# Graph layer and mixture of experts: weight load, residual rows and last tiles rearranged

## What was changed

SyncE asks for W1 as soon as the two experts are known, without the wait for the last stores, in four quarters (expert 0) and two halves (expert 1), then W2, and for the x1 rows after that. The residual rows are made by ScalarE inside the spans. The high part of the second expert's W2 is made by VectorE. The bias matmul moves into the first span's hidden blocks. The last block's transpose gets a bank of its own, and the dummy matmuls change in place and number. The last tiles are finished in three parts by two scalar_tensor_tensor operations per tile on VectorE. ScalarE's loop over the spans is unrolled.

```diff
-HALVES = 2
-W2_AFTER = (3, 5)
+PIECES = ((0, 0, 1), (0, 1, 2), (0, 2, 3), (0, 3, 4), (1, 0, 2), (1, 2, 4))
+EARLY_PIECES = 4
+PIECE_AFTER = (1, 2)
+W2_AFTER = 4
+W2_LOW_AFTER = (5, 7)
+BIAS_AFTER = 1
+RES_AFTER = 2
+FIRST_SUM_AFTER = (4, 6, 7)
-BUSY = (6, 22, 14)
+BUSY = (8, 22, 3)
-    LAST = ((1, 0, SPAN_TILES), (0, SPAN_TILES, SPAN_TILES + 1))
+    LAST = ((1, 0, 0, SPAN_TILES - 1), (1, 0, SPAN_TILES - 1, SPAN_TILES), (0, SPAN_TILES, SPAN_TILES, SPAN_TILES + 1))
...
+        def ps_turn(q):
+            return ps_adj[0] if q == blocks - 1 else ps_t
...
             def fetch_weights():
                 sp.wait_ge(route_v, ROUTE_TOP)
+                for n, (e, lo, hi) in enumerate(PIECES):
+                    if which[e] is None:
+                        which[e] = sp.value_load(top_i[0:1, e:e + 1], min_val=0, max_val=experts - 1)
+                    at = slice(lo * P, hi * P)
+                    sp.dma_start(w1_raw[:, e, :, at], w1[bass.ds(which[e], 1), :, at].rearrange(
+                        "a (k p) f -> p (a k) f", p=P)).then_inc(w1_in[n], 16)
-                fetch_x1(0)
-                fetch_x1(1)
...
                 pass_blocks([e[2] for e in ends], True)
+                fetch_weights()
                 all_stored()
-                fetch_weights()
...
+            fetch_x1(0)
+            fetch_x1(1)
             for q in range(2, spans + 1):
...
+                def make_res(q, b):
+                    if q >= 2:
+                        act.wait_ge(o_made, SPAN_TILES * (q - 1))
+                    act.wait_ge(x1_in[q], 32)
+                    for t in range(SPAN_TILES * q, min(SPAN_TILES * (q + 1), blocks)):
+                        r = act.activation(res[0:BLK, b, t - SPAN_TILES * q, :], x_sb[0:BLK, t, :], ACT.Identity,
+                                           bias=z_shift[0:BLK, t:t + 1], scale=z_rstd[0:BLK, t:t + 1])
+                    r.then_inc(res_made, 1)
...
+                for n in range(EARLY_PIECES):
+                    high_w1(n)
+                for m in range(HB):
+                    gelu_block(0, 0, m, SPAN, None)
+                    if m in PIECE_AFTER:
+                        high_w1(EARLY_PIECES + PIECE_AFTER.index(m))
+                    if m == W2_AFTER:
+                        act.wait_ge(w2_in[0], 16)
+                        act.activation(w2_h[:, 0, :, :], w2_raw[:, 0, :, :], ACT.Copy,
+                                       scale=top_wb[:, 0:1]).then_inc(w2_high, 1)
+                for q in range(1, spans + 1):
+                    b, cols = q % 2, SPAN if q < spans else PAD
+                    for m in range(HB):
+                        gelu_block(q, b, m, cols, SPAN_TILES * (q - 1) if q >= 2 else None)
+                        if m == RES_AFTER:
+                            make_res(0 if q == 1 else q, 0 if q == 1 else b)
+                        if q == 1 and m == TILE_AFTER[1]:
+                            make_res(1, 1)
...
             def turn_z(q):
                 pe.wait_ge(z_made, q + 1)
-                if q >= 1:
+                if 1 <= q < blocks - 1:
                     pe.wait_ge(z_low, q)
...
+                    if m == BIAS_AFTER:
+                        pe.wait_ge(route_v, ROUTE_BIAS - 1)
+                        pe.matmul(ps_bias[:, 0:dim], dense_b[:, :], b2_sb[:, :], start=True, stop=True).then_inc(route_p, 1)
...
+                    if s == steps + 1:
+                        stay_busy(BUSY[0])
                     for q, _ in ended(s - 2):
-                        if s >= steps:
-                            stay_busy(BUSY[0])
                         turn_z(q)
...
+                for n in range(EARLY_PIECES):
                     low_w1(n)
-                make_res(0, 0)
-                make_res(1, 1)
                 for m in range(HB):
                     low_block(0, 0, m, SPAN)
+                    if m in PIECE_AFTER:
+                        low_w1(EARLY_PIECES + PIECE_AFTER.index(m))
+                    if m == BIAS_AFTER + 2:
+                        dve.wait_ge(route_p, 4)
+                        dve.tensor_copy(bias_b[:, :], ps_bias[:, 0:dim]).then_inc(route_v, 1)
+                    if m == W2_LOW_AFTER[0]:
+                        low_w2(0)
+                    if m == W2_LOW_AFTER[1]:
+                        high_w2(1)
+                        low_w2(1)
...
+                def last_part(n):
+                    b, first, lo, hi = LAST[n]
...
+                    for j in range(lo, hi):
+                        o = o_t[0:BLK, b, j - first, :]
+                        g = dve.scalar_tensor_tensor(out=o, in0=o, scalar=last_mv[0:BLK, j, 0:1], in1=gb[0:BLK, 0:dim],
+                                                     op0=ALU.subtract, op1=ALU.mult)
+                    g.then_inc(last_scaled, 1)
                     dve.wait_ge(last_rooted, n + 1)
                     dve.reciprocal(last_rstd[0:BLK, lo:hi], last_dev[0:BLK, lo:hi]).then_inc(last_scaled, 1)
+                    dve.wait_ge(last_scaled, 2 * n + 2)
+                    for j in range(lo, hi):
+                        y = y_out[0:BLK, 1, j, :] if b == 1 else y_last[0:BLK, :]
+                        made = dve.scalar_tensor_tensor(out=y, in0=o_t[0:BLK, b, j - first, :],
+                                                        scalar=last_rstd[0:BLK, j:j + 1],
+                                                        in1=x_sb[0:BLK, blocks - SPAN_TILES - 1 + j, :],
+                                                        op0=ALU.mult, op1=ALU.add)
+                    made.then_inc(last_made, 1)
...
+                last_part(0)
+                sum_tile(spans - 1, 1, SPAN_TILES - 1)
+                last_part(1)
+                sum_tile(spans, 0, 0)
+                last_part(2)
```

More of the change, by code:

```diff
@@ L161, in gnn_moe @@
         last_rstd = sb("last_rstd", [P, SPAN_TILES + 1])
-        last_shift = sb("last_shift", [P, SPAN_TILES + 1])
         with ExitStack() as early_ctx:
@@ L285, in gnn_moe @@
         ps_r = ps_t
+        ps_bias = ps_d[1]
+        def ps_turn(q):
+            return ps_adj[0] if q == blocks - 1 else ps_t
         heads_in, gw_in, small_in, router_in = (sem(n) for n in ("heads_in", "gw_in", "small_in", "router_in"))
@@ L336, in gnn_moe @@
             "gen_load", "gen_gather", "gen_key", "gen_rel", "gen_hot", "gen_mm", "gen_add", "gen_done"))
-        w1_in = [sem(f"w1_in{n}") for n in range(2 * HALVES)]
+        w1_in = [sem(f"w1_in{n}") for n in range(len(PIECES))]
         w2_in = [sem("w2_in0"), sem("w2_in1")]
@@ L355, in gnn_moe @@
         y_gamma, y_made = sem("y_gamma"), sem("y_made")
-        last_stat, last_rooted, last_scaled, last_normed = (sem(n) for n in (
-            "last_stat", "last_rooted", "last_scaled", "last_normed"))
-        last_gamma, last_made = sem("last_gamma"), sem("last_made")
+        last_stat, last_rooted, last_scaled, last_made = (sem(n) for n in (
+            "last_stat", "last_rooted", "last_scaled", "last_made"))
         stored = [sem("stored0"), sem("stored1")]
@@ L453, in fetch_weights @@
                 sp.wait_ge(route_v, ROUTE_TOP)
[L454 to L459, removed]
-                fetch_x1(0)
-                fetch_x1(1)
+                which = [None, None]
+                for n, (e, lo, hi) in enumerate(PIECES):
[4 more added lines that the diff above has]
+                        "a (k p) f -> p (a k) f", p=P)).then_inc(w1_in[n], 16)
                 for e in range(2):
@@ L497, in _ @@
             store(spans - 2, 0)
[L498 to L502, removed]
+            for n, (b, first, lo, hi) in enumerate(LAST):
+                sp.wait_ge(last_made, n + 1)
+                for r, t in row_parts:
+                    if b == 1:
+                        to = out[bass.ds(ROWS * (spans - 1), ROWS), :].rearrange("(t p) d -> p t d", p=BLK)
+                        sp.dma_start(to[r:t, lo:hi, :], y_out[r:t, 1, lo:hi, :]).then_inc(stored[1], 16)
+                    else:
+                        sp.dma_start(out[spans * ROWS + r:spans * ROWS + t, :], y_last[r:t, :]).then_inc(stored[0], 16)
             sp.wait_ge(stored[0], 32 * (spans // 2 + 1))
-            sp.wait_ge(stored[1], 32 * (spans // 2))
+            sp.wait_ge(stored[1], 32 * (spans // 2 + 1))
         @block.gpsimd
@@ L777, in high_z @@
                 for k in range(KD):
-                    a = act.activation(z_ring[:, q % Z_RING, 0, k, :], ps_t[:, PAD * k:PAD * k + PAD], ACT.Copy,
+                    a = act.activation(z_ring[:, q % Z_RING, 0, k, :], ps_turn(q)[:, PAD * k:PAD * k + PAD], ACT.Copy,
                                        accum_out=z_sums[:, k, q:q + 1])
@@ L797, in feed_forward, with high_w1 @@
             def feed_forward():
-                for n in range(2 * HALVES):
-                    e, at = n // HALVES, slice(n % HALVES * hidden // HALVES, (n % HALVES + 1) * hidden // HALVES)
+                def high_w1(n):
+                    e, at = PIECES[n][0], slice(PIECES[n][1] * P, PIECES[n][2] * P)
```

(102 more changed lines are left out.)

## The program it belongs to

```python
# x: (3125, 256); 50000 edges sorted by dst; 8 experts, D 256, F 512, top 2
def reference(...):
    n = layernorm(x)
    x = x + segment_sum(n[src] * w[:, None], dst) @ gnn_w
    z = layernorm(x)
    logits = mean(z, axis=0) @ Wr + br              # one routing for all rows
    r = softmax(logits)
    r = softmax(r * where(load > capacity, capacity / load, 1))
    top_w, top_i = top_k(r, 2); top_w = softmax(top_w)
    h = gelu(z @ W1[e] + b1[e]); y = h @ W2[e] + b2[e]
    out = sum over the two experts of top_w * y
    return x + layernorm(out + z) * gamma + beta
```

## Baseline

| | before |
|---|---|
| median of 3 runs | 510.22 us |
| profiled execution: time, span | 510.1 us, 507.9 us |
| PE busy | 469.2 us (92%) |
| DVE busy | 378.0 us (74%) |
| ACT busy | 294.2 us (58%) |
| POOL busy | 304.3 us (60%) |
| chain that ended last | PE 75%, DVE 11%, ACT 6%, DMA 4%, issue 3% |
| granted clock, mean | 0.978 |
| granted clock, 360 to 370 us | 0.70 |

### Profiler output for the unedited kernel

The page is one execution under the profiler, slowest core; times in us unless marked ns, Lnnn a source line. Parts: engine busy times, 40 slices in busy tenths (PEclk is TensorE's granted clock), DMA queues, the critical chain, the costliest instruction groups (busy, mean ns, idle before and its releaser), DMA issues.

```text
span 507.9 us, 10185 instructions
## 1 busy us (share of the span) xinstructions
PE 469.2 (92%) x3597; PEld 455.5 (90%) x3597; DVE 378.0 (74%) x996; ACT 294.2 (58%) x811; POOL 304.3 (60%) x293
## 2 busy tenths in 40 slices
PE   5896699999999999999999999878799999999993
PEld 4785599999999999999999998877799999999992
DVE  7976857878787778678777784056937888998875
ACT  3597756666676666667577573054845554555442
POOL 5786667777777777777777777402303623662342
PEclk9998899999999999999999999999799999999997
DMA  6887746878778787878787887759990101110112
GB/s 163 231 303 223 215 145 193 273 219 272 235 239 246 250 253 228 245 240 256 218 262 219 265 252 236 233 184 271 277 258 2 32 0 32 32 31 1 32 33 75
DMA packets 45303, 93.61 MB, mean 184 GB/s; under 512 B 6057, under 2 KB 27760, under 8 KB 45248
## 3 DMA queue, kind: packets, MB, share of 16 engines
q0 software_dynamic: 17296, 54.84, 36.1%
q1 hardware_dynamic: 27952, 38.07, 24.9%
HBM read 73.63 MB, written 19.25 MB: 183 GB/s over the span
## 4 chain that ended last, share of the span: by engine, by line
PE 75%; DVE 11%; ACT 6%; DMA 4%; issue 3%; SPq 1%; POOL 0%; DVEq 0%; ACTq 0%; PEldq 0%; POOLq 0%
PE ps_d L950 19%; PE ps_s L965 12%; PE ps_adj L939 12%; PE ps_adj L1019 10%; PE ps_d L1035 7%; PE ps_s L1035 7%; PE ps_t L1019 4%; ACT lo_hot L731 3%; PE ps_adj L907 2%; DMA raw<-table,s_idx 1%; DMA seg_i<-in_dst_dram,h_idx 1%; PE ps_t L977 1%; DMA x_sb<-x_rows 1%; DVE lo_bf L1217 1%; DVE win_wgt L1250 1%
## 5 line engine op out<-in xcount | busy, mean ns | idle before, releaser
L611 POOL DMA_INDIRECT raw<-table,s_idx x204 | 210.5, 1032 | 69.2 <-issue 44.5
L950 PE MATMUL ps_d<-y_rows,adj 125*125 125x256 f32 x975 | 138.8, 290 | 1.4 <-DVE adj L1229 1.4
L950 PEld LDWEIGHTS ps_d<-y_rows,adj 125*125 125x125 f32 x975 | 122.5, 188 | 1.6 <-DVE adj L1229 1.6
L731 ACT ACTIVATE lo_hot<-lo_bf,d_raw 128x125 f32<-128x125 bf16 x325 | 106.9, 400 | 28.0 <-DVE lo_bf L1217 27.8
L939 PE MATMUL ps_adj<-pair_hot,lo_hot 128*125 128x125 f32 x650 | 88.6, 278 | 8.2 <-ACT lo_hot L731 4.6
L965 PE MATMUL ps_s<-raw,win_wgt 128*125 128x256 f32 x612 | 90.2, 284 | 2.9 <-PE ps_s L965 1.5
L939 PEld LDWEIGHTS ps_adj<-pair_hot,lo_hot 128*125 128x125 f32 x650 | 80.6, 193 | 10.3 <-ACT lo_hot L731 5.9
L965 PEld LDWEIGHTS ps_s<-raw,win_wgt 128*125 128x125 f32 x612 | 79.9, 187 | 4.7 <-issue 2.9
L757 ACT CAST adj<-ps_adj 125x500 fp32r<-125x500 f32 (+1 forms) x91 | 53.3, 586 | 50.3 <-PE ps_adj L939 49.9
L1229 DVE TENSOR_TENSOR adj<-ps_adj,adj 125x500 fp32r<-125x500 f32 (+1 forms) x91 | 56.4, 620 | 25.7 <-ACT adj L757 25.3
L1382 DVE TENSOR_TENSOR h_l<-h_x,h_h 128x378 fp32r<-128x378 f32 (+1 forms) x72 | 53.5, 747 | 19.0 <-ACT h_x L815 18.3
(11 more groups left out here) (220 smaller groups left out, 681.5 us busy)
## 6 DMA issues: line engine op xcount, KB each, us to landing
z_cols<-z_ring SPq DMA_DIRECT2D x25, 252.0 KB, 5.1
zt<-z_cols SPq DMA_DIRECT2D x8, 756.0 KB, 12.7
table<-y_rows SPq DMA_DIRECT2D x4, 1120.0 KB
raw<-table,s_idx POOLq DMA_INDIRECT x204, 4.6
x_ring<-in_x_dram SPq DMA_DIRECT2D x25, 125.0 KB
x_rows<-x_ring SPq DMA_DIRECT2D x25, 125.0 KB
x_sb<-x_rows SPq DMA_DIRECT2D x8, 336.0 KB
out_dram<-y_out SPq DMA_DIRECT2D x8, 336.0 KB
```

What stands on the lines that cost most here:

```text
L611: pool.indirect_dma_start(out=raw[:, c % RING, :, :].rearrange("p h d -> p (h d)").bitcast(F32), out_offset=None, in_=table, in_offset=bas ...
L731: a = act.activation(lo_hot[:, u % 3, t, :], lo_bf[:, u % 3, :, t], ACT.Copy, scale=d_wgt[:, at:at + 1])
L950: mm = pe.matmul(ps_d[i % 2][0:BLK, 0:dim], adj[0:BLK, i % 2, a, b, 0:BLK], y_rows[0:BLK, b, y, :], start=(b == 0 and n == 0), stop=(b == ...
```

## A guess before measuring

Bound first by a serial chain (layer norm, routing, weight load and split), then TensorE, then VectorE and the last store. 510.2 - 8.5 - 0.8 = 500.9; predicted 501.0 us, range 498.0 to 505.5.

## On the chip

New time over old: 0.9893, so faster.

The changed kernel took 504.94 us (median of five runs, 500.61 to 505.8) against 509.5 us (five runs, 508.8 to 511.31): a ratio of 0.9893, 95% interval 0.9862 to 0.9923. The median lies in the range of 498.0 to 505.5 us, 3.9 us above the 501.0 that was forecast. The gain is 4.6 us; the forecast's sum had 9.3 (8.5 and 0.8).

A forecast was written before the change was run, and what follows sets the result against it.

The forecast's parts named there:

- the forecast's sum: Whole kernel: 510.2 us less 8.5 at the first second-layer tile and 0.8 at the end gives 500.9 us.
- The start: Routing to first expert matmul: weights asked for early, in quarters, bring that matmul to about 344.0 us, 3.7 earlier.
- The first second-layer tile: Start of the second layer: the old stall goes, bias matmul (0.7) moves in; tile starts about 8.5 us earlier.
- two weight passes: Before the first second-layer tile: two VectorE passes over the second weights, near 1.27 us each, end about 358.5.
- the old stall: Between first expert matmul and first second-layer tile: stall behind residual rows awaiting their load, then low clock; goes after the change.
- The end: Last tiles: three already normed and two scaling operations instead of a ScalarE round trip save about 0.8 us.
- The rival: Before the first tile TensorE idles some 2 us, clock stays low a whole span: costs 10 us, gives 511; slower 0.02.

## Looking back

### Why the prediction was right, and where it was not

**The main cause of the gain is that the residual rows have left the start of the experts' stage: VectorE no longer makes them there, and GpSimd's additions, which wait for them, start later.** With that move alone, in the kernel before, the time was 502.94 us beside 509.9 (0.9874), against 502.75 for the whole change beside the same runs. The first tile of the second layer came 5.6 us earlier from the end of the graph stage (30.15 us behind the first dummy matmul instead of 35.78). Of these, 3.3 us came by holding GpSimd back alone (32.44 us).

Asking early for the weights is the smaller part: put back behind the stores, the changed kernel took 504.73 instead of 502.75 us, intervals overlapping, and its trace was 3.1 us longer from the first dummy matmul on. The parts don't add up. With all the edits the first tile came another 2.4 to 3.0 us earlier than with the rows alone (27.78 and 27.19 us), and the span's end 1.7 to 2.6 us (168.8 and 169.7 us behind the first dummy matmul against 171.4), as some was lost again to a lower clock and in the tail; the medians, 502.75 and 502.94 us, don't separate the two.

**The start, forecast 3.7 us earlier for the first expert matmul: right.** In the two traces of the changed kernel it came 3.1 and 3.6 us earlier, counted from the first dummy matmul (16.42 us to 13.34 and 12.80).

**The first second-layer tile, forecast 8.5 us earlier: right in size.** It came 8.0 and 8.6 us earlier (35.78 us to 27.78 and 27.19). Of the two weight passes that were put at 1.27 us each, one took 0.75 and one 1.28.

**The reason given for the old stall, rows that waited for their load: wrong.** The forecast laid the stall before the change to residual rows waiting for their load. That wait was 0.30 us. Three residual rows then took 3.90 us because GpSimd was adding at the time: with GpSimd's additions held back and nothing else changed, the rows took 1.06 us behind the same wait for the load, TensorE's longest wait there became 0.90 us instead of 3.38, and the kernel took 505.88 us beside 509.37 (0.9941). GpSimd's hold was 2.8 of the 3.9 us. So the step that failed was to read a chain of waits with "load, then residual rows" in it as a late load: the rows' own length gave it away. The forecast for the first tile came out all the same, as the rows leave VectorE's start by either reading; that is luck.

**The end, forecast 0.8 us less: wrong, and again for GpSimd's hold.** From the first tile to the end of the span the profiled changed kernel took 141.0 us against 140.9, 0.2 more before rounding. VectorE's last operation came 1.0 us later from the first tile (138.1 against 137.1), and 0.9 came back behind it (2.9 us from that operation to the end of the span instead of 3.8), where one tile is left to be stored instead of four; that the stores are the reason was not tested. The forecast had no term for GpSimd beside the two scaling operations per tile; the first of them, on two tiles, took 3.25 us beside GpSimd's last span and 0.88 with GpSimd's work cut to a few columns, and from the first tile to VectorE's last operation passed 2.3 us less then (137.24 us against 139.58, both with a first tile of 4.62 us). The Trainium skill, page "SBUF — State Buffer", section "Who interferes with whom", says that a VectorE instruction with two SBUF inputs contends with a GpSimd instruction that reads SBUF. By the same section of the Trainium skill the port pair that the two engines share is an exclusive lock, and the order of issue decides which of them blocks. These traces agree: GpSimd's two operations ran from 486.05 us to 489.85, the scaling operations, with two SBUF inputs, from 486.89 to 490.14, 0.3 us past them, while in the kernel before a tile sum, with one of its inputs in PSUM, kept to 0.42 us beside the same GpSimd work. The old ending had its scaling on ScalarE, and VectorE's multiplications by gamma came after GpSimd's work.

**The rival, a clock that falls in the new wait: it came true, but short.** The forecast's rival had the clock fall as TensorE idles before the first second-layer tile, stay low for a whole span and cost 10 us. TensorE waits 1.7 to 1.8 us there; in the profiled execution the clock stayed at 1.00, in three other traces with such a wait it fell to 0.50 and the tile took 4.6 instead of 3.1 us. Filling the wait with dummy matmuls kept the clock up and brought 1.5 us in the trace (501.63 us, a gain that the times alone don't separate from 502.75).

**The sum, 500.9 us, against 504.94.** It was taken from 510.2 us; from the 509.5 that the kernel before measured beside the changed one it would be 500.2, and the gap 4.7. So the kernel is faster clear of noise (the interval of the ratio ends at 0.9923), but it gained 4.6 us, half of the 9.3 of the sum, and the median lies 0.6 us below the upper end of the range, 505.5. In the profiled pair, where the clock stayed up before the first tile, the gain behind the first dummy matmul is 7.8 us: the tail is 1.0 short of the sum (0.2 more instead of 0.8 less), the first tile 0.5. The fall of the clock before the first tile takes 1.5 us in an execution that has it. The rest of the median's gap, some 2 us, is not settled. The same kernel in later executions had a median of 502.75 us, 2.2 less. The mean granted clock goes with the time: of nine executions, three of 500.45 to 501.45 us had 0.984 to 0.987, and six of 504.05 to 505.8 us, the four slower ones of the first measurement among them, had 0.975 to 0.981. None of the six left a trace, so where they ran at the lower level is open. In eight traces the graph stage, which the change doesn't touch, ended anywhere from 328.4 to 332.9 us.

### What to carry to other kernels

Look at the length of an operation before its wait: here VectorE work that took over three times its length alone (3.90 us against 1.06, 3.25 against 0.88) stood beside a busy GpSimd, and was short again with GpSimd out of the way. Such work can go to another engine or to another time. Ahead of putting VectorE operations with two SBUF inputs into a tail, see what GpSimd does in the same microseconds. A wait that a change moves rather than removes can cost the clock as well (1.5 us here); seven dummy matmuls in it kept the clock up and didn't delay the tile behind them.

### What the runs showed that was not expected

- Where TensorE waited 1.66 us before the first second-layer tile the clock stayed at 1.00, after 1.79 us it fell; after 2.12 us, ahead of the first expert matmul with the request put back behind the stores, it fell too, and there twelve matmuls took 3.84 instead of 2.34 us. The fall is not fixed to a place in the program: in the profiled execution of the changed kernel it came in the dummy matmuls of the routing, where 44 of them took 6.81 us instead of 5.18, behind a wait of 1.4 us that the other traces have as well without a fall. So the length of a wait alone doesn't tell.
- An unchanged graph stage ended 4.5 us apart in eight traces, as much as the whole measured gain; without a mark behind it the two profiled spans would have overstated the change by 1.8 us. In the trace where it ended last, at 332.93 us, TensorE had waited 2.62 us for gathered rows at 323 to 326 us, and the granted clock was 0.50 from 328 to 330 us.
